# Attention and a gated layer on one core: the values trail the scores by four steps instead of five

**Trace summary.** The page is one execution under the profiler, slowest core; times in us unless marked ns, Lnnn a source line. Parts: engine busy times, 40 slices in busy tenths (PEclk is TensorE's granted clock), DMA queues, the critical chain, the costliest instruction groups (busy, mean ns, idle before and its releaser), DMA issues.

```text
span 1036.8 us, 28070 instructions
## 1 busy us (share of the span) xinstructions
PE 976.6 (94%) x10846; PEld 841.4 (81%) x10846; DVE 872.3 (84%) x1647; ACT 806.7 (78%) x1254; POOL 581.6 (56%) x968
## 2 busy tenths in 40 slices
PE   4789999999999999999999999999999977999997
PEld 3688888898889888988988898889888965787775
DVE  4689989998999899989998898999899985556674
ACT  5589889998899899989988899999999964433321
POOL 4445645565566556655665566566555764456522
PEclk9889999999999999999999999999999989999998
DMA  4099989999999999889999999999899992000100
GB/s 126 1 179 201 173 171 191 203 184 184 189 196 190 187 193 199 182 184 206 197 167 184 191 203 171 201 201 179 180 170 211 195 185 72 1 23 19 40 21 20
DMA packets 594193, 159.98 MB, mean 154 GB/s; under 512 B 580880, under 2 KB 593808, under 8 KB 594064
## 3 DMA queue, kind: packets, MB, share of 16 engines
q1 hardware_dynamic: 594064, 158.23, 80.6%
HBM read 13.47 MB, written 2.10 MB: 15 GB/s over the span
## 4 chain that ended last, share of the span: by engine, by line
PE 65%; DVE 23%; POOL 4%; issue 3%; ACT 2%; DMA 2%; SPq 0%; POOLq 0%; DVEq 0%
PE scores L738 10%; PE scores L740 8%; PE scores L739 8%; DVE prob L1402 7%; DVE scores L1394 6%; PE latent L764 5%; PE latent L766 4%; PE latent L765 4%; PE shared L645 4%; PE scores L645 3%; PE shared L646 3%; PE shared L647 3%; PE scores L647 3%; PE scores L646 3%; DVE negmax L1397 2%
## 5 line engine op out<-in xcount | busy, mean ns | idle before, releaser
L1402 DVE TENSOR_TENSOR prob<-prob 128x640 f16<-128x640 f32 (+7 forms) x384 | 375.2, 977 | 0.0
L1070 ACT ACTIVATE prob<-scores,negmax 128x640 f32<-128x640 f32 (+7 forms) x384 | 330.4, 860 | 30.7 <-DVE negmax L1397 15.4
L1007 ACT ACTIVATE prob<-prob 128x640 f16<-128x640 f32 (+7 forms) x384 | 309.9, 807 | 27.1 <-DMA probT<-prob 2.1
L738 PE MATMUL scores<-kT_hi,q_hi 128*128 128x512 f32 (+2 forms) x688 | 273.6, 398 | 2.8 <-DVE kT_lo L1323 1.4
L1394 DVE CUSTOM_DVE_ANT_0 scores<-scores,mask 128x640 f32<-128x640 f32 (+7 forms) x256 | 219.9, 859 | 50.9 <-PE scores L740 50.9
L764 PE MATMUL latent<-v_hi,probT 128*128 128x65 f16 x2176 | 243.8, 197 | 5.2 <-DMA probT<-prob 5.0
L764 PEld LDWEIGHTS latent<-v_hi,probT 128*128 128x128 f16 x2176 | 197.1, 97 | 55.1 <-issue 31.9
L740 PE MATMUL scores<-kT_hi,q_lo 128*128 128x512 f32 (+2 forms) x688 | 241.4, 351 | 0.0
L739 PE MATMUL scores<-kT_lo,q_hi 128*128 128x512 f32 (+2 forms) x688 | 240.6, 350 | 0.0
L765 PE MATMUL latent<-v_lo,probT 128*128 128x64 f16 x2176 | 240.3, 192 | 0.0
L766 PE MATMUL latent<-v_hi,probT 128*128 128x65 f16 x2176 | 239.0, 193 | 0.0
(11 more groups left out here) (202 smaller groups left out, 1803.5 us busy)
## 6 DMA issues: line engine op xcount, KB each, us to landing
probT<-prob SPq DMA_TRANSPOSE x384, 3.8
out_T<-L_attn_x SPq DMA_DIRECT2D x4, 512.0 KB, 5.7
wqn<-L_attn_wq SPq DMA_DIRECT2D x8, 256.0 KB, 4.1
wo_sb<-L_attn_wo SPq DMA_DIRECT2D x16, 128.0 KB, 2.8
x_res<-L_attn_x SPq DMA_DIRECT2D x4, 512.0 KB, 4.0
out<-result SPq DMA_DIRECT2D x8, 256.0 KB, 2.1
wqr<-L_attn_wq SPq DMA_DIRECT2D x16, 64.0 KB, 3.1
w_int<-L_ffn_wq_down SPq DMA_DIRECT2D x2, 352.0 KB, 5.3
```

The lines of the kernel that those rows point to most:

```text
L738: pe.matmul(dst, qh, kh, start=True, stop=False)
L1007: return act.activation(dst, src, ACT.Copy, **kw)
L1070: act.activation(prob[:, g % PROB_SLOTS, 0:w], scores[:, g % SCORE_SLOTS, st["first"]:st["first"] + w], ACT.Exp, bias=negmax[:, r, part:pa ...
L1402: dve.tensor_tensor(split_of(g, 1), prob[:, g % PROB_SLOTS, 0:w], split_of(g, 0), ALU.subtract)\
```

**Starting point.**

- time, median of 3 runs: 1037.07 us (1037.06 to 1038.52)
- profiled execution: time, span: 1038.6 us, 1036.8 us
- granted TensorE clock, mean: 0.984
- busy: PE, VectorE (DVE), ScalarE (ACT), GpSimd (POOL): 976.6, 872.3, 806.7, 581.6 us
- chain that ended last: PE, DVE, POOL: 65%, 23%, 4%
- DMA transposes of the probabilities: 384, median 3.8 us from issue to landing
- the queue of the dynamic DMAs: 80.6% of 16 engines' span

**Computes.**

```python
# x: (1, 2048, 256), 16 heads, 2048 tokens, causal
q = (x @ wq.T).reshape(B, S, 16, 192);  q_nope, q_pe = q[..., :128], rope(q[..., 128:])
kv = x @ wkv_a.T;  kv_lat, k_pe = kv[..., :64], rope(kv[..., 64:])
q_lat = einsum('bshd,hdc->bshc', q_nope, wkv_b[:, :128])
kv_cache = rmsnorm(kv_lat, kv_norm_w)
scores = (einsum('bshc,btc->bsht', q_lat, kv_cache) + einsum('bshr,btr->bsht', q_pe, k_pe)) * SCALE
attn = softmax(where(causal, scores, -1e30))
out = einsum('bshc,hdc->bshd', einsum('bsht,btc->bshc', attn, kv_cache), wkv_b[:, 128:])
attention = out.reshape(B, S, 2048) @ wo.T
# the layer: x = x + layernorm(attention(layernorm(x)))
#            x = x + layernorm(down(silu(gate(layernorm(x))) * up(layernorm(x))))
```

**Modification.** One constant is smaller. Each add_values(g - LAG) moves one step ahead, and with it, through the list finish, the copy of the sums and the weighing (now at step 6j+9 instead of 6j+10) and the reciprocals and scaling (6j+10 instead of 6j+11). In a unit these are now steps 3 and 4 instead of 4 and 5. After the last step four steps' values are left instead of five. The projection, the turning of queries and outputs, the rings of buffers, and ScalarE's order of its other copies are as before. In one unit of a pair GpSimd also splits the next pair's weights at step 3, in its order now behind the weighing instead of ahead of it.

```diff
@@ -47,7 +47,7 @@
 
 UNITS = NT // 2
 STEPS = 6 * UNITS
-LAG = 5
+LAG = 4
 SCORE_SLOTS = 3
 PROB_SLOTS = 3
 TURN_SEMS = 6
```

**Estimate beforehand.** The prediction took TensorE and VectorE together to set attention's pace, with little slack on either. Its terms summed as 1037 + 15 + 2 - 3 = 1051 us; it predicted 1050 us, 1033 to 1068 in 8 of 10 cases.

**After the run.** Change in run time: +3.8%.

The changed kernel took 1077.53 us (median of 4 runs, 1076.09 to 1078.69), against 1037.8 us before (4 runs, 1037.06 to 1041.8): the ratio is 1.0384, 95% interval 1.0361 to 1.0408, some 40 us slower. The profiled execution took 1076.09 us, its span is 1074.3 us, and the mean granted TensorE clock is 0.982 against 0.984, so the clock has no part in it.

The account below looks back on a forecast made before the run.

Parts of the forecast that it names:

- the direction: Sign of the whole kernel's time change: slower by over 0.2%, given chance 0.7.
- VectorE would stand behind GpSimd's rotation: Attention units: the earlier reciprocal waits for GpSimd's rotation, about 0.75 us in some 50 of 64 units, 37 us.
- 40% of it, 15 us, would reach the end: VectorE's new standing in attention: 40% of 37 us lengthens the kernel, as VectorE stands for scores anyway.
- the transposes' shorter lead would cost 2 us: Value products in attention: four steps leave about 1.5 us in hand, so 7.1 us of transpose waits may grow 2 us.
- 3 us would come back from the shorter tail and the order of the value products: After attention four steps' values remain instead of five, and after the projection a shorter step's values precede scores: 3 us back.
- ScalarE now copies queries and sums in one step: Rival from the experiments, on ScalarE: the sums copy sharing a step with the query copy causes the loss; no chance given.

**Why the direction was right and the size too small.**

**The main cause.** The change takes the reciprocals of the attention sums one step earlier on VectorE, while GpSimd still rotates the next queries before it adds up the weights. VectorE then waits for GpSimd, and this wait closes a ring through GpSimd, VectorE and ScalarE that takes longer than the same work took before. That it is the rotation which closes the ring is read from the chain of waits; that the reciprocals' place makes the loss is shown by times. With values four steps behind and only the reciprocals and scaling put back into their old step, the kernel took 1049.96 us instead of 1077.53. With values five steps behind and only the reciprocals and scaling one step early it took 1084.9 us, 48.6 above its base of 1036.31; some 10 us of these come of a split of weights that stands ahead of the total in that kernel and not in the changed one. The place of the reciprocals is both enough for the loss and the larger part of it: 27.6 of some 40 us.

**That VectorE would stand behind GpSimd's rotation: right.** The prediction put it at about 0.75 us in some 50 units, 37 us. The trace has 31.3 us in 46 waits, between 120 and 900 us. (The units with a split of the weights, which it left out of the 50, are only 7.) Putting the reciprocals back left 2.2 us of it.

**That 40% of it, 15 us, would reach the end: the step that failed.** Free of late transposes (with transposes of half the size in both kernels), the place of the reciprocals cost 35.9 us (1066.87 against 1030.99). VectorE waited 30.5 us more for the total. On top of that came 11.5 us that the prediction had no term for: VectorE's small minimum over the maxima, which used to follow the reciprocals at once, now met a long product on GpSimd and took 0.34 us instead of 0.15 on average. Of these 42 us only 6.1 were made up by shorter standing for scores. With full transposes the 27.6 us come close to the 29.1 us of waits for the total that went (31.3 - 2.2), but that is luck in part: 11.3 us more of the minimum and 12.8 us less of standing for scores nearly cancel there.

The argument for 40% had been that VectorE stands for scores anyway and would make up the delay there, and that GpSimd would run faster while VectorE stands. GpSimd's busy time was 581.6 us before and 580.8 us after. And making up works only for a delay that comes once; this one sits in a ring of waits. Query copy on ScalarE, rotation and total on GpSimd, reciprocal, two steps of VectorE's work, low queries and maxima, exponential on ScalarE, next query copy: 12.7 us for a round in the unit shown, in which no piece without visible work is over 0.8 us. The same unit took 12.27 us before, and the next two went from 11.56 and 11.48 to 12.42 and 12.68 us. Where the ring takes longer than the unit took before, idle time elsewhere hardly repays it. Before the change the total was ready 1.02 us ahead of its reciprocal in the unit read (708.54, 709.56), so that link was slack and the ring open. The prediction did not add up this round.

**That the transposes' shorter lead would cost 2 us: the second term that was mis-sized.** The value products' waits for them rose from 7.1 to 26.3 us. With the reciprocals in their old step, halving the transposes took the time from 1049.96 to 1030.99 us, 19 us; the kernel before gains under 1 us from it (1036.62 against 1037.25). With the reciprocals early it was 10.7 us (1077.53 against 1066.87). The prediction worked with the median landing of 3.8 us and 1.5 us in hand, and its own figures don't give the 1.5: four steps of 2 us less 3.8 are 4.2. The median isn't where it hurts. Of the 19 us, 16.1 lie in seven of the 64 units, at the start of the pairs of heads. In one of them, with full transposes and the reciprocals in their old step, a transpose landed 5.22 us after the subtraction that released it; TensorE wanted it 2.8 us after that subtraction and stood for 2.46 us. In another place a transpose landed after 5.00 us and TensorE stood only 0.37 us.

**That 3 us would come back from the shorter tail and the order of the value products: right in sign, small by half.** With late transposes out of the way, four steps instead of five were 5.6 us faster (1030.99 against 1036.62). In the two profiled executions the stretch from a rotation on GpSimd near 80 us to the last one was 3.6 us shorter (727.2 against 730.9 us), and what follows the last rotation 3.0 us shorter (219.1 against 222.1 us). The way to that first rotation scatters: the kernel before reached it at 82.3 us, and at 79.0 us with half transposes. So these figures are rough. What in the first stretch brought it, the order of the products or the earlier copy and weighing of the sums, was not measured apart.

**The sum.** In the order 5.6 us back, 19 for transposes, 27.6 for the reciprocals' place, it gives 1036.6 - 5.6 + 19 + 27.6 = 1077.6 us. It closes by construction, as each term is the difference of two neighbouring kernels; taken the other way round the reciprocals' place is 35.9 us and the transposes are 10.7. The prediction came to 1051 us. That ScalarE now copies queries and sums in one step, a rival, has no loss left to explain: the kernel with both copies in one step, the reciprocals in their old step and half transposes was faster than its base.

**GpSimd's rotation.** One of its six multiplications in the unit shown took 1.32 us instead of 0.46: it started at 515.39 while VectorE's subtraction with both inputs in SBUF ran from 514.98 to 516.38, and ended 0.33 us after it. The next ran beside VectorE's maxima, read from PSUM, and took 0.46 us. The Trainium skill, page "SBUF — State Buffer", section "Who interferes with whom", says that a VectorE instruction with two SBUF inputs contends with a GpSimd instruction that reads SBUF, and that a reduction doesn't on this chip. By that rule the trace agrees, 1.32 against 0.46 us. VectorE's small minimum goes the same way from the other side: it reads two SBUF inputs, began at 520.74 inside a GpSimd product that ran from 519.93 to 521.29, ended 0.02 us after it, and took 0.57 us instead of 0.14. The longer multiplication lies inside the ring, but it was there before the change too (a median of 1.18 us for one of the six before); no run here took it away.

**What to carry to other kernels.**

When a constant moves a stage earlier, everything that follows it in the step list moves too, and its operands may come by another path that did not move: list the latest input of each moved instruction, and check it against the trace. Add up every ring that runs through several engines' fixed orders over one period, and compare the round with the time that the same unit took before; here 36 of 42 us on such a ring reached the end, although VectorE still stood 29 us for scores. Look also at what a moved instruction now runs beside: a small one grew to more than twice its time. Here the two effects of one constant can be had apart, and the lag of the products should be set by the latest transposes, not by the median.

**What the runs showed of the hardware.**

A transpose of half the blocks doesn't land in half the time: in the changed kernel the median fell from 3.6 to 2.6 us, and yet the waits for it fell from 26.3 to 4.9 us. The kernel before gained under 1 us (1036.62 against 1037.25 us), although the dynamic DMA queue's share fell from 80.6% to 43.4% of 16 engines' span: with a lead of five steps, the busy share of the queue had next to no price here.
